# The recurrence's first loads and branch transfers issued inside the last turn of the attention layers

## What was changed

The tile `raw2` now outlives the layers' block under the name `end_loads`, and the recurrence's weights, constants and rows are views of it. SyncE issues the first row load and the seven other loads at the end of its part of the layers, when the last turn's sums of squares are done (`ss_done` of the last turn). GpSimd issues seven of the eight branch transfers in the last turn, between the normalizing of the probabilities and the splitting of the hidden tiles, once the turn before has written its result (`x_out`). They no longer wait for one another. The eighth, for the chunk of the last turn, is issued when the recurrence's block begins. The recurrence's first addition now waits for seven transfers instead of one, and the later ones for those seven or eight.

```diff
+def late_views(late):
+
+    both = lambda slot: late[:, slot, :].rearrange("p (k n) -> p k n", k=KT)
+    return {"x_rows": late[:, 0:2, :].rearrange("p a t -> p (a t)").rearrange("p (s d) -> p s d", s=SUB),
+            "WkT": both(2), "WrT": both(3), "WoT": both(4), "weightT": both(5),
+            "disha": late[:, 6, 0:DIM], "mean": late[:, 6, DIM:DIM + P], "decay_cols": late[:, 7, 0:2 * KT]}
+
+def rows_of_chunk(a, n):
+    return a["x"][n * CHUNK:(n + 1) * CHUNK, :].rearrange("(s p) d -> p s d", p=P)
+
+def add_branch_to_layers(pool, m, n, signal):
+    tokens = slice(n * CHUNK, (n + 1) * CHUNK)
+    pool.dma_start(m["XT"][:, :, tokens], m["gate_branch"][:, :, tokens], accum_op=ALU.add).then_inc(signal, 16)
...
+        m["end_loads"] = keep("end_loads", [P, 2 * PAIRS, CHUNK])
+        m["dc_loaded"], m["dc_x_in"], m["dc_branch_in"] = sem("dc_loaded"), sem("dc_x_in"), sem("dc_branch_in")
...
-        raw2 = sb("raw2", [P, 2 * PAIRS, CHUNK])
+        raw2 = m["end_loads"]
...
+            views = late_views(m["end_loads"])
+            now(sp, ss_done, TURNS - 1)
+            load(views["x_rows"], rows_of_chunk(a, 0), m["dc_x_in"])
+            load(views["mean"], a["mean"], m["dc_loaded"])
+            load(views["decay_cols"], a["decay_cols"], m["dc_loaded"])
+            for name in ("WkT", "WrT", "weightT", "WoT"):
+                load(views[name], a[name].rearrange("(k p) n -> p k n", p=P), m["dc_loaded"])
+            load(views["disha"], a["disha"], m["dc_loaded"])
...
                 norm_probs(n)
                 if more:
                     carry(n + 1, next_starts_layer)
+                else:
+                    now(pool, x_out, n - 1)
+                    for c in range(CHUNKS - 1):
+                        add_branch_to_layers(g, m, c, m["dc_branch_in"])
                 split_hidden(n)
...
-            load_rows(0)
-            load(mean_of[:, :], a["mean"])
-            load(time_cols[:, :], a["decay_cols"])
-            for dst, name in ((WkT, "WkT"), (WrT, "WrT"), (dense, "weightT"), (WoT, "WoT")):
-                load(dst[:, :, :], a[name].rearrange("(k p) n -> p k n", p=P))
-            load(disha[:, :], a["disha"])
...
-            def add_branch(n):
-                earlier(pool, branch_in, n)
-                pool.dma_start(XT[:, :, n * CHUNK:(n + 1) * CHUNK], m["gate_branch"][:, :, n * CHUNK:(n + 1) * CHUNK],
-                             accum_op=ALU.add).then_inc(branch_in.sem, 16)
-
-            for n in range(CHUNKS):
-                add_branch(n)
+            add_branch_to_layers(pool, m, CHUNKS - 1, branch_in.sem)
...
-                now(dve, branch_in, n)
+                now(dve, branch_in, max(n, CHUNKS - 2))
```

More of the change, by code:

```diff
@@ L2098, in stage_decay @@
         ps, XT, ident = m["ps"], m["XT"], m["ident"]
[L2099 to L2105, removed]
+        views = late_views(m["end_loads"])
+        x_rows = views["x_rows"]
+        WkT, WrT, WoT, dense = views["WkT"], views["WrT"], views["WoT"], views["weightT"]
+        disha, mean_of, time_cols = views["disha"], views["mean"], views["decay_cols"]
         first = time_cols[:, KT:2 * KT]
@@ L2111, in stage_decay @@
         eps = sb("dc_eps", [P, 1])
-        x_rows = sb("x_rows", [P, SUB, DIM])
         x1 = sb("x1", [P, 4, KT, CHUNK])
@@ L2133, in stage_decay @@
         rows_out = sb("rows_out", [P, SUB, DIM])
-        loaded = sem("dc_loaded")
+        loaded = m["dc_loaded"]
         N_LOADS = 7
@@ L2139, in stage_decay @@
         decay_ready = sem("dc_decay_ready")
-        x_in = signal("x_in", 16)
-        branch_in = signal("branch_in", 16)
+        x_in = Signal(m["dc_x_in"], 16)
+        branch_in = Signal(m["dc_branch_in"], 16)
         turned = signal("turned", KT)
@@ L2178, in _ @@
         def _(sp):
-            def load(dst, src):
-                sp.dma_start(dst, src).then_inc(loaded, 16)
             def load_rows(n):
                 earlier(sp, turned, n)
-                sp.dma_start(x_rows[:, :, :], a["x"][n * CHUNK:(n + 1) * CHUNK, :].rearrange("(s p) d -> p s d", p=P))\
-                    .then_inc(x_in.sem, 16)
+                sp.dma_start(x_rows, rows_of_chunk(a, n)).then_inc(x_in.sem, 16)
             def store_rows(n):
```

## The computation

```python
x = L0_attn_idx                                   # [1, 4096, 256]
xn = _layernorm(x)
x = x + _L0_attn_ref(xn, ...) + _L0_ffn_ref(xn, ...)
#       gated state-space branch   two layers of windowed attention + gated feed-forward
xn = _layernorm(x)
# _L1_attn_ref: k, r = xn @ Wk.T, xn @ Wr.T; v = r; y = wkv recurrence over time(k, v); (sigmoid(r) * y) @ Wo.T
# _L1_ffn_ref:  xn @ weight.T + (xn summed over groups of 64 channels) @ disha
x = x + _L1_attn_ref(xn, Wk, Wr, Wo, time_decay, time_first) + _L1_ffn_ref(xn, weight, disha)
return x
```

## The kernel as it stood

| | |
|---|---|
| median of 3 runs | 1876.35 us (1873.70 to 1876.93) |
| profiled execution, own time | 1875.68 us |
| span of the profile | 1873.7 us, mean granted clock 0.967 |
| TensorE busy | 1658.7 us (89%) |
| VectorE busy | 1271.6 us (68%) |
| ScalarE busy | 1106.4 us (59%) |
| GpSimd busy | 587.6 us (31%) |

### One profiled run, no edit

How to read it: one execution, slowest core, us unless ns; L and a number is a source line. 1 busy time by engine, 2 the same in 40 slices (tenths; PEclk the granted TensorE clock), 3 DMA queues, 4 the chain that set the end, 5 groups by cost and what they waited for, 6 DMA issues and landing times. The chain is left out here.

```text
span 1873.7 us, 35034 instructions
## 1 busy us (share of the span) xinstructions
PE 1658.7 (89%) x11012; PEld 886.3 (47%) x11128; DVE 1271.6 (68%) x2814; ACT 1106.4 (59%) x2406; POOL 587.6 (31%) x791
## 2 busy tenths in 40 slices
PE   3669999958999999999999999999999999767996
PEld 3534444425445455454554545545445454334665
DVE  7744545355967769678686686866968768428986
ACT  4724343336766667666676676756766667417773
POOL 1437575603314134142341422413324133210000
PEclk9889999979999999999999999999999999879998
DMA  3741313141221302213132231121311201052110
GB/s 104 193 131 52 103 51 97 58 102 22 57 45 22 67 20 47 45 22 67 22 80 57 75 68 23 44 45 22 67 36 31 55 20 38 1 119 54 53 39 34
DMA packets 77302, 107.13 MB, mean 57 GB/s; under 512 B 10856, under 2 KB 52920, under 8 KB 76984
## 3 DMA queue, kind: packets, MB, share of 16 engines
q1 hardware_dynamic: 75064, 102.16, 21.5%
q0 software_dynamic: 2176, 4.19, 1.4%
HBM read 57.70 MB, written 14.90 MB: 39 GB/s over the span
## 5 line engine op out<-in xcount | busy, mean ns | idle before, releaser
L2049 POOL TENSOR_SCALAR norm_work<-norm_work,inv_sums 128x256 f32<-128x256 f32 x512 | 257.4, 515 | 230.6 <-DVE inv_sums L1740 229.8
L1943 ACT ACTIVATE norm_work<-masked,neg_top 128x256 f32<-128x256 f32 x512 | 255.0, 499 | 90.3 <-DVE neg_top L1732 81.7
L2057 POOL TENSOR_TENSOR wide<-hidden,wide 128x512 bf16<-128x512 f32 x80 | 108.4, 1355 | 569.3 <-ACT wide L1984 569.3
L1732 DVE CUSTOM_DVE_ANT_0 masked<-banks,mask 128x256 f32<-128x256 f32 x496 | 188.2, 419 | 19.8 <-PE banks L1435 12.1
L1453 PE MATMUL banks<-ident,norm_work 128*128 128x128 f32 x1024 | 156.4, 282 | 41.7 <-ACT wide L1950 21.9
L100 PE MATMUL banks<-oT,layer_parts 128*128 128x512 bf16 x448 | 170.4, 380 | 0.8
L99 PE MATMUL banks<-oT,layer_parts 128*128 128x512 bf16 x432 | 164.4, 381 | 4.8 <-issue 2.4
L98 PE MATMUL banks<-oT,layer_parts 128*128 128x512 bf16 x417 | 159.2, 382 | 4.8 <-DVE oT L1801 4.4
L1453 PEld LDWEIGHTS banks<-ident,norm_work 128*128 128x128 f32 x1024 | 110.3, 141 | 96.3 <-POOL norm_work L2049 46.4
L1469 PE MATMUL banks<-wide,V 128*64 128x128 f32 x2048 | 143.4, 280 | 0.0
L1469 PEld LDWEIGHTS banks<-wide,V 128*64 128x64 f32 x2048 | 108.9, 136 | 27.7 <-issue 25.0
(11 more groups left out here) (334 smaller groups left out, 3634.0 us busy)
## 6 DMA issues: line engine op xcount, KB each, us to landing
halves_swapped<-raw SPq DMA_DIRECT2D x256, 128.0 KB, 2.3
rope<-in_rope SPq DMA_DIRECT2D x64, 256.0 KB, 4.6
late<-in_weights SPq DMA_DIRECT2D x16, 523.0 KB, 5.2
next_layer<-late SPq DMA_DIRECT2D x16, 261.5 KB, 3.8
tk_x<-in_x SPq DMA_DIRECT2D x8, 512.0 KB, 4.3
layer_parts<-lags SPq DMA_DIRECT2D x8, 512.0 KB, 7.8
gate_branch<-ACC SPq DMA_DIRECT2D x8, 512.0 KB, 3.1
x_rows<-in_x SPq DMA_DIRECT2D x8, 512.0 KB, 4.3
```

Of the source, the lines that this page charges most:

```text
L1732: v.tensor_tensor_reduce(masked(u, e), ps[:, bank, at:at + 2 * WINDOW], mask_first[:, :] if first and w == 0 else mask[:, :], 1.0, -MASKED ...
L1943: f(probs[:, u % (DEEP + 1), e, :], masked(u, e), ACT.Exp, scale=-1.0, bias=neg_top[:, u % DEEP, e:e + 1], accum_out=sums[:, w, h:h + 1]). ...
L2049: g.tensor_scalar(probs[:, u % (DEEP + 1), e, :], probs[:, u % (DEEP + 1), e, :], inv_sums[:, w, 2 * p + e:2 * p + e + 1], 1.0, ALU.mult, ...
L2057: g.tensor_tensor(hh[:, LO, j, :], hidden[:, j % 2, :], hh[:, HI, j, :], ALU.subtract)\
```

## A guess before measuring

The prediction took the recurrence's opening to be bound by latency: 8.4 to 9.3 us of waiting off the path plus 0 to 4 us from the clock, together about 10 us, giving 1866.3 us, range 1860 to 1870.

## Measured

New time over old: 0.9946, so faster.

| | before | with the change |
|---|---|---|
| median | 1873.70 us (5 runs, 1871.15 to 1876.93) | 1862.53 us (5 runs, 1860.50 to 1866.43) |
| ratio | | 0.9946, 95% interval 0.9934 to 0.9959 |
| profiled execution, span | 1873.7 us | 1864.4 us |
| TensorE mean granted clock | 0.967 | 0.970 |

The kernel is faster by 11.2 us between the medians. The ratio puts it at 10.1 us, between 7.7 and 12.4.

What follows compares the result with a forecast made beforehand.

Steps and rivals of the forecast that it cites:

- The wait that was removed: At the recurrence's opening, the first mean product starts at 1650.5 to 1651.4 instead of 1659.77: 8.4 to 9.3 us saved.
- both waits: In the recurrence's block, VectorE's addition waits until 1657.11 for the first branch transfer, the mean product until 1659.77 for disha.
- The clock: At the recurrence's mean and perhaps variance products, full clock saves 0 to 4 us more; most likely it falls a little later.
- The feared cost: In the layers' last turn, GpSimd issues until about 1647, hidden-tile split up to 16 us late, about 1883 us; slower 0.04.
- 6.4 us for each: In the layers' last turn, even at the old 6.4 us pace the branch transfers end at about 1647.4, before the block opens.
- The total: Over the whole kernel, together about 10 us saved, giving 1866.3 us; faster by over 0.2% 0.92.

## Review

### Why the prediction was right

The main cause: before the change, the recurrence's first mean product stood 11.54 us behind the last write of the layers, because the first branch transfer and the weight loads were issued only when the recurrence's block opened. With both issued inside the layers' last turn it stands 2.51 us behind. That is 9.03 us off the path. Another 3.16 us came off the next stretch in the trace, the arithmetic up to the second chunk's reciprocal root, since TensorE, no longer idle that long, kept its full clock for longer.

- **The wait that was removed.** The prediction put the mean product 8.4 to 9.3 us earlier, worked out from the transposes and the addition alone. It was 9.03. That this is the cause was shown by putting about the same wait back into the changed kernel (multiplications on VectorE, no added transfer): 11.89 us from the last write to the mean product, and 1872.60 us against 1873.00 for the kernel before.
- **Both halves are needed.** The prediction named both waits but gave no price for each alone. With only the loads early the kernel took 1871.04 us and the mean product still stood 10.26 us behind the last write, waiting for the first branch transfer; with only the branch transfers early it took 1874.00 us, with the mean product at 10.93 us, behind the last load. Against 1873.00 neither is a clear change. With only the loads early, part of the wait that stayed is a collision: with the first rows on chip early, the next row load was issued 0.58 us behind the first branch transfer, and a transfer with such a neighbour took 8.2 to 8.3 us from issue to next issue where lone ones took 6.3 to 6.5. With a lone transfer the loads alone would have saved about 3 us, an estimate from these times. In the kernel before, the waits ran side by side and ended at 1657.11 + 1.29 = 1658.40 us (the addition done) and 1659.77 us (the last load in), so taking one away uncovers the other. Together they give 9.03 us where the parts alone give 1.89 at most.
- **The clock.** This term was under-sized. The prediction allowed 0 to 4 us and took about 1, as it expected the clock to fall "a little later". It also counted only the 4.7 us before the transposes as idle time; TensorE had been idle for another 5.62 us between them and the mean product. The clock did fall: in the changed kernel it was 1.00 from 1652 to 1656, then 0.86, 0.78 and 0.74. But the first mean products took 1.99 us from their start to VectorE's answer (1653.90 to 1655.89) instead of 3.82, which is 1.83 us and by itself more than the 1 us taken. The variance products took 3.29 (1658.32 to 1661.61) instead of 3.82, another 0.53. The second chunk's transposes were 0.88 us shorter (1.06 against 1.94), but only 0.29 of that reached the path, as the addition behind them also waits for VectorE's normalizing. The last 0.51 came off the second chunk's own mean and variance steps. Together that is 3.16 us: the stretch from the first mean product to the second chunk's reciprocal root took 23.95 us instead of 27.11. One trace tells this stretch to about 1.3 us only (two more kernels with a wait of over 10 us had 25.95 and 25.84 us), so 1.9 us is beyond the scatter. Two runs show that it is the clock and not the traffic: 40 products that nobody reads, put on TensorE during the old wait, shortened the stretch to 22.48 us and the kernel to 1870.13 us with the branch transfers still beside it; the wait put back, with no transfer from 1660 to 1666, made it 27.06 us.
- **What the Trainium skill says of it.** Its page TensorE: Matmul & The Clock Gate (What's actually happening) says that the clock has two levels and follows how busy the array has been of late, with the low one as the default. The windows here agree: with TensorE idle before it the first mean product ran at a granted clock of 0.50, with the idle time filled at 1.00.
- **The feared cost.** The strongest way to the other side was that GpSimd would be held in issuing seven transfers until about 1647. It issued them in 7.96 us and then sat idle for 21.79 us more, and they had landed 26 us before the layers ended. As a bound the prediction took 6.4 us for each, the pace when every one waits for the one before; back to back, the seven took about 21 us, 3.0 each. They cost the layers nothing that the traces show: the changed kernel's trace was 2.11 us behind that of the kernel before ahead of the first early load, and still 2.11 us behind when the last turn's feed-forward part began, with all transfers over. From the end of the sum `mid` to the last write the layers took 36.89 us with the transfers beside them and 36.72 and 36.97 us in two kernels with none there (the one with the 40 unused products, and the one with only the loads early). The 35.85 us in the trace of the kernel before is shorter because TensorE's clock rose sooner there: its products came every 0.22 instead of 0.43 us from 3.0 us into the feed-forward part on, and in the changed kernel from 5.1 us on, with no transfer running in either.
- **The total.** The recurrence's start gained 12.2 us by the traces. The medians moved by 11.2 us, and the ratio of 0.9946 is 10.1 us, 7.7 to 12.4 by its interval. The forecast of 1866.3 was 10.1 us below a median before of 1876.35 from three runs; over five runs that median is 1873.70. So of the 3.8 us by which the time came out below the forecast, 2.65 are a starting point that was too high and about 1.1 a gain that was larger.

### What to carry to other kernels

- At a border between stages, list every transfer that the first operation of the next stage needs, and when each lands. If two end within a microsecond or two of each other, moving either alone buys little (here 1.28 and 0.61 us of 9.03), and a trial of one half can look like proof that neither matters.
- When a load is issued earlier, look at what its consumer then releases earlier. Here the next row load came to lie beside the one transfer that everything waited for, and that transfer took 1.7 to 2.0 us longer than a lone one.
- Price a wait on the critical path with what it does to TensorE's clock. Here 9.0 us less of waiting took another 3.2 us off the arithmetic behind it in the trace, as part of the products ran at 2.4 instead of 1.2 GHz.
- When executions scatter by half as much as the expected gain, measure from a mark inside the trace (the last write of one stage to the first product of the next) and not by the span. Such a stretch scatters too: the same wait was 11.54 and 10.97 us in two kernels that hold the same transfers.

### What the runs showed of the hardware

- Accumulating transfers of 512 KB from DRAM to SBUF, issued by GpSimd: one at a time, each waiting for the last, they come every 6.4 us; seven issued back to back take about 3.0 us each, at some 205 GB/s. The first one after the block opens took 8.04 us from its issue to the addition that needs it with the row and weight loads beside it, and 7.98 us with one 512 KB row load issued 0.58 us behind it. From issue to next issue, two transfers with such a row load took 8.26 and 8.24 us, two without 6.50 and 6.30. The Trainium skill, in DMA: Bandwidth & Descriptors (Anatomy of one DMA — SWDGE (gpsimd) path), fits a GpSimd transfer as 2.0 us plus the bytes at 436 GB/s. By that, an estimate for 512 KB is 3.2 us. The accumulating transfers measured here took about twice that from one issue to the next when each waited for the last, and more with a row load beside them; the measurement decides.
- Forty products of 0.22 us, which compute nothing that is used, made the kernel before the change 2.9 us faster between medians (ratio 0.9984, interval 0.9972 to 0.9995), by keeping TensorE busy through a wait for DMA.
- Left open: how long the weight loads take with no branch transfer beside them at the opening of the block. In the run with only the branch transfers early the eighth transfer still ran beside them, so it wasn't told apart. Open too is why the clock behind waits of 10 us and more came back sooner in some traces than in others: from 1652 to 1678 it was 0.50 before the change, 0.66 with only the loads early and 0.64 with only the branch transfers early.
